# Layers of a graph network that follow each other without free turns, with a sixth row slot

## The diff under test

The ring gets a sixth slot. The search starts in turn 0; the layers start in turns 3, 13 and 23, and the last rows and messages take turns 33 to 43, so that no turn between them is free. In the loading turns ScalarE normalises eight tiles of the second layer norm and VectorE two, instead of six and four. On TensorE the two halves of the first products are interleaved with the two transposes of the second network, on VectorE the additions likewise with the mixing of the destination rows. SyncE issues the source rows behind the table stores and the sums. GpSimd gathers destination rows in halves between the neighbour gathers of a layer, and all gathers of the last layer stand ahead of the scatters (ten pairs ahead instead of eight).

```diff
-RING = 5
+RING = 6
...
-SEARCH = 1
+SEARCH = 0
 LOAD = 2
-LAYER = (LOAD + 1, LOAD + 12, LOAD + 23)
-LAST = LOAD + 34
+LAYER = (LOAD + 1, LOAD + 11, LOAD + 21)
+LAST = LOAD + 31
 XG, GB = 3, 4
-ACT_TILES, DVE_TILES = range(6), range(6, UNIT)
-KEPT = tuple((n, LOAD + n - 1) for n in range(EUNITS)) + ((10, 12), (11, 13), (12, 14), (13, 22), (14, 24), (15, 25),
-                                                          (16, 26), (17, 35), (18, 36), (19, 37))
+KEPT = tuple((n, LOAD + n - 1) for n in range(EUNITS)) + ((10, 11), (11, 11), (12, 12), (13, 13), (14, 16), (15, 18),
+                                                          (16, 20), (17, 26), (18, 28), (19, 30))
...
     return 16 * UNIT * ((unit - PAIRS) // RING + 1)
+def act_tiles(turn):
+    return 8 if within(turn, LOAD) is not None else 6
...
                     load(turn + 3)
-                pair = within(turn + 1, LAST)
-                if pair is not None:
-                    load_sources(pair)
                 l, pair = layer_of(turn)
...
                     load_sums(turn + 1)
+                pair = within(turn + 1, LAST)
+                if pair is not None:
+                    load_sources(pair)
                 pair = within(turn, LAST)
...
-            def rows_unit(n):
+            def rows_unit(n, halves=(0, 1)):
                 u = n % XG
-                if n >= XG:
+                if n >= XG and 0 in halves:
                     pool.wait_ge(xg_out[u], 16 * (n // XG))
                     order()
                     if n - XG < EUNITS:
                         pool.wait_ge(zx_full, 2 * (n - XG) + 2)
                         order()
-                for k in range(UNIT):
+                for k in range(halves[0] * HALF, (halves[-1] + 1) * HALF):
                     pool.indirect_dma_start(
...
             order()
-            for n in range(EUNITS + 3):
+            for n in range(EUNITS + 4):
                 rows_unit(n)
...
             order()
-            table_stored(0)
-            for pair in range(EUNITS):
-                neighbours(0, pair)
-                if pair == 5:
-                    rows_unit(EUNITS + 3)
-            for n in range(EUNITS + 4, EUNITS + 7):
-                rows_unit(n)
-            table_stored(1)
-            for pair in range(EUNITS):
-                neighbours(1, pair)
-            for n in range(EUNITS + 7, 2 * EUNITS):
-                rows_unit(n)
+            for l in range(2):
+                table_stored(l)
+                neighbours(l, 0)
+                for pair in range(1, EUNITS):
+                    neighbours(l, pair)
+                    if 2 <= pair <= 7:
+                        rows_unit(EUNITS + 4 + 3 * l + (pair - 2) // 2, (pair % 2,))
             table_stored(2)
-            ahead = PAIRS + 4 - LAST
+            ahead = min(EUNITS, PAIRS + 4 - LAST)
             for pair in range(ahead):
...
                 if first:
-                    for k, h in enumerate((ha, hb)):
-                        pe.wait_ge(done[f"F{k}"], nth(f"F{k}", turn, "h2"))
-                        claim(f"N{k}", turn, "first")
-                        tall(f"N{k}", h, WS[:, 0:H], H)
+                    pe.wait_ge(done["F0"], nth("F0", turn, "h2"))
+                    claim("N0", turn, "first")
+                    tall("N0", ha, WS[:, 0:H], H)
                 if second:
                     pe.wait_ge(z2_dve, before + 1)
                     pe.wait_ge(z2_act, before + 1)
                     claim("F2", turn, "z2")
                     transposes("F2", z2[:, 0:HALF, :])
+                if first:
+                    pe.wait_ge(done["F1"], nth("F1", turn, "h2"))
+                    claim("N1", turn, "first")
+                    tall("N1", hb, WS[:, 0:H], H)
+                if second:
+                    claim("F1", turn, "z2")
+                    transposes("F1", z2[:, HALF:UNIT, :])
                 if load is not None:
...
                 if second:
-                    claim("F1", turn, "z2")
-                    transposes("F1", z2[:, HALF:UNIT, :])
                     w = W1S if before < PAIRS else W1
...
                     tall("N0", ga, W2[:], H)
-                    if search is not None:
-                        spread_src(turn, 2 * search + 1, 1)
+                if search is not None:
+                    spread_src(turn, 2 * search + 1, 1)
+                if second:
                     pe.wait_ge(done["F1"], nth("F1", turn, "w1"))
...
                 if second:
-                    tiles += [("z2", k) for k in ACT_TILES]
+                    tiles += [("z2", k) for k in range(act_tiles(turn))]
                 if side:
...
                                                     scale=rstd[:, before % 2, col:col + 1])
-                        if what == "z2" and k == ACT_TILES[-1]:
+                        if what == "z2" and k == act_tiles(turn) - 1:
                             last.then_inc(z2_act, 1)
...
                 if side:
-                    normalise(7)
+                    normalise(1 + act_tiles(turn))
                 if second:
                     drain("F2", turn, "z2", ga[:], K1)
+                    drain("F1", turn, "z2", gb[:], K1)
                 if load is not None:
                     drain("F0", turn, "zx0", state[:, cols(2 * load)], K1)
                 if mail is not None:
                     drain("F0", turn, "ea1", ea[0:H, 1], H, relu=False)
-                if second:
-                    drain("F1", turn, "z2", gb[:], K1)
                 if side:
...
                         dve.wait_ge(full["F1"], nth("F1", turn - 1, "z2"))
-                    for k in DVE_TILES:
+                    for k in range(act_tiles(turn), UNIT):
                         last = nc.vector.tensor_scalar(z2[:, k, 0:H], own_rows(before)[:, k, :],
...
                         add_rows(u, turn, "side", XS[:, c % GB], XS[:, c % GB])
-                if first:
-                    if unit >= PAIRS:
-                        dve.wait_ge(td2_added, unit - PAIRS + 1)
-                    for k in range(2):
+                if first and unit >= PAIRS:
+                    dve.wait_ge(td2_added, unit - PAIRS + 1)
+                for k, (name, g) in enumerate((("F2", ga), ("F1", gb))):
+                    if first:
                         add_rows(k, turn, "first", own_rows(unit, k), own_rows(unit, k))
-                if mail is not None:
-                    dve.wait_ge(done["F2"], nth("F2", turn, "msg0"))
-                    sum_messages(2 * mail)
-                if second and before >= PAIRS:
-                    for k, (name, g) in enumerate((("F2", ga), ("F1", gb))):
+                    if second and before >= PAIRS:
                         dve.wait_ge(done[name], nth(name, turn, "z2"))
                         c = 2 * (before - PAIRS) + k
                         dve.wait_ge(scanned, 3 * CHUNKS + c + 1)
                         nc.vector.scalar_tensor_tensor(out=g[0:H, :], in0=g[0:H, :], scalar=eps1[0:H, :],
                                                        in1=state[0:H, cols(c)], op0=ALU.mult, op1=ALU.add)\
                             .then_inc(h_mixed, 1)
+                if mail is not None:
+                    dve.wait_ge(done["F2"], nth("F2", turn, "msg0"))
+                    sum_messages(2 * mail)
                 if first:
```

## What the kernel has to compute

```python
h = relu(layernorm(x))                      # x: 50000 x 96, fp32
for i in range(3):                          # SAGE layers, the same weights
    s = segment_sum(h[src], dst)            # 12500 edges, dst sorted
    h = h @ W_self.T + b + (s / max(deg, 1)) @ W_neigh.T
    if i < 2: h = relu(h)
x = x + h
h = relu(layernorm(x))
ea = edge_attr @ W_edge.T + b_edge          # GINE layer
aggr = segment_sum(relu(h[src] + ea), dst)
y = (1 + eps) * h + aggr
return x + relu(y @ W1.T + b1) @ W2.T + b2
```

## Where the time went without the edit

| Quantity | Value |
| --- | --- |
| profiled execution, its span | 1114.51 us, 1112.7 us |
| TensorE busy | 983.4 us (88%) |
| VectorE, ScalarE, GpSimd busy | 866.4, 590.8, 655.1 us |
| granted TensorE clock, mean | 0.959 of full speed |
| TensorE busy of 20 us, at 340 and at 920 us of the span | 19.75, 13.69 us |
| a layer turn (last products at 341.47 and 360.54 us) | 19.1 us |
| start of side products to next use of gathered rows (333.29 to 346.40 us) | 13.1 us |
| a turn with messages, no destination rows (757.36 to 777.65 us) | 20.3 us |
| a turn with destination rows alone (1040.02 to 1057.26 us) | 17.2 us |
| TensorE's waits for edge rows | 28.9 us, 8 times |
| TensorE's wait for sums (TD), late in the span | 6.4 us, once |
| one indirect gather on GpSimd, the gap behind it | 1.0 us, 0.3 us |
| store of table rows, issue to landing | 2.7 us |

### Its profile

How to read it: one execution, slowest core, us unless ns; L and a number is a source line. 1 busy time by engine, 2 the same in 40 slices (tenths; PEclk the granted TensorE clock), 3 DMA queues, 4 the chain that set the end, 5 groups by cost and what they waited for, 6 DMA issues and landing times.

```text
span 1112.7 us, 19188 instructions
## 1 busy us (share of the span) xinstructions
PE 983.4 (88%) x6350; PEld 759.0 (68%) x6350; DVE 866.4 (78%) x3333; ACT 590.8 (53%) x1127; POOL 655.1 (59%) x614
## 2 busy tenths in 40 slices
PE   0899999998999999999999999999988877897981
PEld 0677777877867777777777777777766655665661
DVE  3779998999788878788878787888866777766650
ACT  0466676667464555555555555557644554564540
POOL 2715544555477577677775647776552488436465
PEclk9999999999899999999999999999988988898995
DMA  5413433344344333434443434354455455443400
GB/s 139 111 63 108 138 95 106 93 124 121 90 143 124 109 109 107 116 109 124 148 139 97 116 95 120 96 181 151 129 150 139 97 137 136 125 103 96 123 29 22
DMA packets 131670, 126.76 MB, mean 114 GB/s; under 512 B 104863, under 2 KB 107889, under 8 KB 131475
## 3 DMA queue, kind: packets, MB, share of 16 engines
q1 hardware_dynamic: 112372, 96.65, 29.1%
q0 software_dynamic: 19200, 28.89, 11.0%
HBM read 76.68 MB, written 49.57 MB: 113 GB/s over the span
## 4 chain that ended last, share of the span: by engine, by line
PE 66%; DVE 15%; DMA 4%; ACT 4%; SPq 4%; issue 3%; POOL 2%; POOLq 0%; DVEq 0%
PE F L553 30%; PE N L563 24%; PE F L547 6%; DVE st L896 6%; PE F L556 5%; DMA er<-in_edge_attr 3%; ACT ga L729 2%; DVE R L943 2%; POOL out L495 2%; DVE hits L954 1%; SPq L388 1%; PE F L593 1%; SPq L392 1%; DVE z L936 1%; PE F L604 1%
## 5 line engine op out<-in xcount | busy, mean ns | idle before, releaser
L477 POOL DMA_INDIRECT G<-neigh_table,q_idx x300 | 320.3, 1068 | 172.6 <-issue 86.5
L462 POOL DMA_INDIRECT xg<-in_x,x_idx x200 | 218.9, 1095 | 179.6 <-ACT zx L765 102.6
L943 DVE TENSOR_TENSOR R<-R,N 128x480 f32<-128x480 f32 x200 | 125.9, 649 | 90.7 <-PE N L563 90.7
L729 ACT ACTIVATE ha<-F 97x640 f32<-97x640 f32 x150 | 104.8, 699 | 155.6 <-PE F L547 124.9
L495 POOL DMA_INDIRECT out<-R,end_idx x100 | 113.4, 1134 | 95.3 <-DVE R L943 67.3
L896 DVE BATCH_NORM_STATS2 st<-R 128x6 f32<-128x96 f32 x1000 | 164.5, 243 | 4.0
L729 ACT ACTIVATE ga<-F 97x640 f32<-97x640 f32 x100 | 70.0, 700 | 153.4 <-PE F L547 123.0
L553 PE MATMUL F<-ha,WS 97*97 97x512 f32 (+1 forms) x400 | 137.8, 460 | 10.9 <-DMA TD<-neigh_table 6.4
L547 PE MATMUL F<-ident,z 128*97 128x128 f32 x1000 | 132.4, 277 | 15.0 <-DVE z L936 7.6
L553 PE MATMUL F<-hb,WS 97*97 97x512 f32 (+1 forms) x400 | 131.0, 442 | 0.0
L547 PEld LDWEIGHTS F<-ident,z 128*97 128x97 f32 x1000 | 116.3, 167 | 16.9 <-issue 14.1
(11 more groups left out here) (131 smaller groups left out, 1651.2 us busy)
## 6 DMA issues: line engine op xcount, KB each, us to landing
R<-in_x SPq DMA_DIRECT2D x40, 480.0 KB, 3.9
out<-R SPq DMA_DIRECT2D x40, 480.0 KB, 2.6
neigh_table<-T SPq DMA_DIRECT2D x60, 240.0 KB, 2.7
TD<-neigh_table SPq DMA_DIRECT2D x60, 240.0 KB, 4.7
x_slots<-xg SPq DMA_DIRECT2D x20, 480.0 KB, 3.7
G<-neigh_table,q_idx POOLq DMA_INDIRECT x300
XS<-x_slots SPq DMA_DIRECT2D x20, 240.0 KB, 3.5
R<-x_slots SPq DMA_DIRECT2D x10, 480.0 KB, 3.4
```

The costliest lines, as they stand in the source:

```text
L462: pool.indirect_dma_start(out=xg[:, u, k, :], out_offset=None, in_=x, in_offset=bass.IndirectOffsetOnAxis(ap=x_idx[:, n * UNIT + k:n * UNI ...
L477: pool.indirect_dma_start(out=G[:, c % GB, k, :], out_offset=None, in_=table[l], in_offset=bass.IndirectOffsetOnAxis(ap=q_idx[:, c * HALF ...
L729: nc.scalar.activation(to, F[name][0:rows, 0:COLS], ACT.Relu if relu else ACT.Copy)\
L943: nc.vector.tensor_tensor(to, rows, Nb[f"N{k}"][:, 0:HALF * H].rearrange("p (t f) -> p t f", f=H), ALU.add).then_inc(done[f"N{k}"], 1)
```

## Timing with the edit

The kernel now needs 2.4% more time.

The changed kernel takes 1142.88 us (median of four runs, 1140.75 to 1155.11) against 1117.92 us before on the same chip: ratio 1.0245, 95% interval 1.0172 to 1.0318. It is slower by some 25 us, where a gain of 16 us was forecast. The profiled execution took 1143.65 us with a span of 1141.8 us, 29.1 us more than before.

The account below looks back on a forecast made before the run. TensorE was taken to set the pace through most of the span, with its idle time in the late turns to be won. 1118.4 - 36 + 20 gives about 1102 us, range 1086 to 1114.

Parts of the forecast that it names:

- 4 to 5 us of stall at each of two boundaries, 9 us: Changes of layers: storing the last table rows (2.7 us) and gathering five tiles within 13 us stalls, costing 9 us.
- 133 us become 113: Schedule: three free and three overlapping turns become three message and three destination-row turns (20.3 and 17.2 us), 20 us less.
- Edge rows and the sums: Four remaining overlapping turns: sums issued ahead of SyncE's held queue bring edge rows some 4 us earlier, gaining 10 us.
- The late wait for the sums: Near the end: the sixth slot removes the wait of load, scatter and sums, gaining 6 us.
- TensorE's order: Second half of first products waits behind normalisation and transposes: 6 us over loading turns; message turns' delayed statistics, 5 us.
- The sentence on the slower side (1125 us): Slower if order lengthened loading and message turns by 1.2 to 2.6 us, boundaries cost store plus two gathers, clock fell; chance 0.10.

## Review

### Why the prediction was wrong

The forecast was 1102 us, from 36 us of gains and 20 us of costs. The changed kernel took 1142.9. The gains of the new orders came, and were larger than forecast; the gain of the schedule did not exist. Its cost was put at 9 us, about a quarter of the 34.6 us that came at the changes of layers, and a further 18.4 us inside the layers were not in the sum.

**The main cause.** Layers that follow each other without a free turn leave TensorE without gathered rows. With the free turns and the old places of the row gathers put back, and nothing else, the changed kernel took 1089.4 us instead of 1142.9: the schedule costs 53.5 us. Most of that is the free turns: with the row gathers in their old places, taking the free turns out cost 47.7 us (1089.4 to 1137.1), and with the row gathers in halves 39.0 us (1103.9 to 1142.9). The halves cost 14.5 us with the free turns and 5.8 without.

In the turns it looks like this. The first two changes of layers took 37.8 and 28.6 us against an undisturbed layer turn of 18.7, and the third, into the last rows, 21.8 against 16.2: 34.6 us too much. Two late turns in each of the second and third layer took 20.2, 26.6, 20.3 and 26.1 us, 18.4 us too much. That makes 53.0 us. Some 4 us at the first change are not the free turn's: with the free turns back the clock falls at the same place, and the free turn there takes 17.9 us and not 13.7. With the free turns TensorE's wait for gathered rows fell from 29.5 to 0.5 us, and its 5.9 us wait for rows at the third change to 0.2. The stalls cost more than these waits, because the granted clock was 0.67 and 0.72 in the two 20 us stretches at the first change: ten products that take 1.28 us took 2.34.

**"4 to 5 us of stall at each of two boundaries, 9 us" was the step that was most mis-sized.** It compared one store and five gathers with the 13 us before the first use, and left out four things. The first table had to wait for ten destination row tiles that the change put ahead of it on GpSimd (13 us). A layer uses ten gathered tiles in its first turn, not five. The third change, into the last rows, stalls as well (5.6 us). And the clock falls around the wait. The first two changes cost 19.1 and 9.9 us. With nine of ten of the last destination units' row gathers left out, the three changes still cost 11.1, 10.0 and 6.0 us: 27.1 us that these rows do not explain.

**The rows in halves were not in the sum at all.** The change spreads the gathers of destination rows, half a unit at a time, between a layer's neighbour gathers. Six of a layer's ten turns then hold 15 gathers each, and TensorE's turn is 18.7 us. At 1.3 us each they are 19.5 us of GpSimd's time; in the trace GpSimd issued only 13 in a turn (65 in the five turns from 389.69 to 483.24 us), because two of them, beside VectorE's scans, took 2.41 and 1.34 us instead of 1.00. In the changed kernel GpSimd ran 182 us without a pause in the second layer and then stood idle for 25.6 us behind the table. Leaving most of these gathers out removed every long turn inside the layers and 8 us at the first change; the layers became 26.3 us shorter. Putting them into that pause instead, where they stood before the change, removed the long turns too, but made the changes of layers 30.0, 36.2 and 27.4 us long (1137.1 us).

**"133 us become 113" gave the schedule a gain that the new orders bring without it.** It priced the exchange of three free turns and three overlapping turns, with both messages and destination rows, by the old profile, with overlapping turns of 30.0 us and message turns of 20.3. But the same change mends the overlapping turns: with the free turns in place they took 24.0 us. And its order makes a message turn 22.5 us (784.03 to 896.63 us, five turns). At these prices the exchange is 3 x (13.7 + 24.0) = 113 us for 3 x (22.5 + 16.7) = 118 us, no gain. A turn that is taken out of the layers comes back at the end, since there are 51 turns in either schedule.

**Edge rows and the sums: right in kind, too small.** On SyncE's queue the sums now go ahead of the source rows, which held it for 11.0 us, and the edge rows come earlier; TensorE's waits for them went from 28.9 to 0.4 us, and the four turns with both messages and destination rows take 23.3 us on average, against 29.0 for the seven before. I had counted 2.5 us a turn. The late wait for the sums (6.4 us) is gone too. SyncE's order and the sixth slot were not tried alone, so their shares stay open.

**TensorE's order: right in kind, too small.** Normalisation and transposes ahead of the second half of the first products lengthened a loading turn from 22.8 to 23.8 us, and a message turn from 20.3 to 22.5; I had 6 and 5 us in all. With both halves together again, and the schedule as changed, the kernel took 1108.0 us, 35 us less: loading turns of 22.8 us and message turns of 20.3 again (the late stage 12.3 us shorter), and 11.1 us less in the layers, where GpSimd kept up: its stream of 130 gathers in the third layer was 5.6 us shorter and TensorE's ten turns 3.7 us longer. So the 18.4 us of long turns inside the layers need the schedule and this order together, and stand in both the 53.5 and the 35 us. The free turns and the old order together were not run. The start of that kernel was still 8.8 us longer than before in its one profile, little more than profiles of the same start differ; the search in turn 0 does not account for it, since the changed kernel with that alone put back took 1142.3 us. That remainder stays open.

The sentence on the slower side (1125 us) named two of these places, the boundaries with the clock and the order, but neither GpSimd's queue nor the exchange.

### What to carry to other kernels

A turn that looks empty on the busy engine may be the time in which another engine gets ahead: before it is taken out, follow the producer's queue over a whole stage, and add up store, wait and every gather that the first consumer needs. A schedule is priced with the durations that the rest of the same change leaves, not with those of the old profile; here the order that mended the late turns had already taken the gain of moving work out of them. And work that is off the critical path is only free while its engine has slack per turn: 15 gathers of 1.3 us in a turn of 18.7 us have none, and beside VectorE's scans they took longer still.

### What was not expected of the hardware

TensorE's granted clock fell to its lower level before the long wait, not only in it: at 315 to 317 us it had waited 0.94 and 0.30 us for VectorE's scans, and the next ten products already took 2.19 us instead of 1.36; from 318.7 to 321.2 us the granted clock was 0.50. With the free turns back the same happened, behind waits of 0.93 and 0.30 us. The changed kernel's lines:

```profile
315.12 1.36 PE L563 MATMUL N<-WN,S 97*128 97x97 f32 x10 [0.94 <-DVE S L980]
316.78 2.19 PE L563 MATMUL N<-WN,S 97*128 97x97 f32 x10 [0.30 <-DVE S L980]
```

The Trainium skill (TensorE: Matmul & The Clock Gate, What's actually happening) names 1.2 GHz as the idle level of a gate with two levels; the pair of 2.34 and 1.28 us for the same products agrees with two levels.

GpSimd's gathers ran longer beside VectorE's scans: 2.41 and 1.34 us in a layer turn of the changed kernel, 1.00 us elsewhere. With both halves of the first products together again the longer of the two took 1.2 to 1.7 us in most turns; what makes the difference is not shown.

An order that made the consumer faster made the kernel slower: with the layers without free turns, a layer turn 0.37 us shorter on TensorE came with slower gathers on GpSimd and with 18.4 us of stalls inside the layers, which the older order did not have.
